# An adaLN transformer block on eight cores: the first norm's modulation by column tiles, and the loads and the order of chunk 1 around it

## The diff under test

- CA and SA leave USES. Their weights come as four column tiles of 128 columns each for both (512 KB a tile) into front_sb; each tile has its own product, copy, sum and columns, woven with chunk 0.
- Chunk 0 of x is loaded in two halves, each with its own statistics, root and norm.
- Both key tiles of chunk 0 are accumulated side by side, column tile by column tile.
- The loads are reordered. Before: condition, x 0, CA, SA, key weights, x 1, query weights, value weights, GA, x 2. After: half of x 0, condition, other half, tile 0, key weights, tiles 1 to 3, query weights, x 1, value weights, x 2, and GA behind the restacking of chunk 0.
- Chunk 1: statistics behind ("K", 0, 1), norm behind ("Q", 0, 0), turned behind ("V", 0, 1).
- The constant rows of the key stacks: GpSimd fills one group, ScalarE one at the start and eight pieces behind the uses of ONES_AT. own_row, used by the gates, is made later; there are fewer keep_clock products.

```diff
-USES = [("P", 0, CA), ("S", 0, CA), ("P", 0, SA), ("S", 0, SA), ("K", 0, 0), ("K", 0, 1), ("Q", 0, 0), ("V", 0, 0), ("V", 0, 1),
+USES = [("K", 0, 0), ("K", 0, 1), ("Q", 0, 0), ("V", 0, 0), ("V", 0, 1),
...
-TURN_X = (("V", 0, 0), ("V", 1, 0), ("K", 2, 1))
-SECOND_SPLIT = (("V", 0, 0), ("V", 1, 0), ("Q", 2, 0))
+TURN_X = (("V", 0, 1), ("V", 1, 0), ("K", 2, 1))
+SECOND_SPLIT = (("V", 0, 1), ("V", 1, 0), ("Q", 2, 0))
...
-STATS_AT = (None, ("V", 0, 0), ("V", 1, 0))
-NORM_AT = (("K", 1, 0), ("V", 1, 1))
+ONES_AT = [("Q", 0, 0), ("V", 0, 0), ("K", 1, 0), ("K", 1, 1), ("K", 2, 0), ("Q", 2, 0), ("V", 2, 0), ("V", 2, 1)]
+STATS_AT = (("K", 0, 1), ("V", 0, 1), ("V", 1, 0))
+NORM_AT = (("Q", 0, 0), ("K", 1, 0), ("V", 1, 1))
...
# SyncE
+        sp.dma_start(xin[:, 0, 0:CT // 2, :], x[0][:, 0:CT // 2, :]).then_inc(first_half_loaded, 16)
         sp.dma_start(cond_in[:, :, :], cT).then_inc(c_loaded, 16)
-        load_x(0)
-        load_mod(CA)
-        load_mod(SA)
+        sp.dma_start(xin[:, 0, CT // 2:CT, :], x[0][:, CT // 2:CT, :]).then_inc(x_loaded[0], 16)
+        load_front(0)
         load_w(KINDS.index("K"))
+        for jt in range(1, KT):
+            load_front(jt)
+        load_w(KINDS.index("Q"))
         load_x(1)
-        load_w(KINDS.index("Q"))
         load_w(KINDS.index("V"))
-        load_mod(GA)
         load_x(2)
         restack_keys(sp, 0, range(2))
         restack_queries(sp, 0, range(1))
+        load_mod(GA)
...
# TensorE
+        def front_partial(jt):
+            pe.wait_ge(front_loaded[jt], 16)
+            wait(pe, front_out, jt)
+            for kt in range(KT):
+                rows = slice(HD * kt, HD * (kt + 1))
+                mm = pe.matmul(M[rows, 0, 0:2 * P], cond[:, kt, :], front_sb[:, jt, kt, :], start=True, stop=True, tile_position=(0, HD * kt))
+            mm.then_inc(front_done, 1)
...
-        keep_clock(24, M[:, 0, 0:P])
+        keep_clock(18, A[:, 0, 0:P])
         pe.wait_ge(cond_ready, 1)
-        pe.wait_ge(selectors_ready, 2)
-        keep_clock(9, M[:, 0, 0:P])
+        pe.wait_ge(selectors_ready, 1)
+        keep_clock(6, A[:, 0, 0:P])
+        front_partial(0)
+        keep_clock(2, A[:, 0, 0:P])
+        front_sum(0)
+        keep_clock(4, A[:, 0, 0:P])
+        front_partial(1)
+        turn_x(0, range(KT))
+        front_sum(1)
+        pe.wait_ge(w_hi_ready[0], 1)
+        pe.wait_ge(w_lo_ready[0], 1)
+        first_keys_high(0)
+        front_partial(2)
+        first_keys_high(1)
+        front_sum(2)
+        front_partial(3)
+        first_keys_low(0)
+        front_sum(3)
+        first_keys_low(1)
+        first_keys_high(2)
+        first_keys_high(3)
+        first_keys_low(2)
+        first_keys_low(3)
...
# ScalarE
+        ones_rows(1, slice(0, HG))
...
-        for use in uses_of(0)[:4]:
-            evacuate(USE_AT[use])
+        front_piece(0)
         high_w(0)
-        split_x(0, range(KT))
+        front_piece(1)
+        split_x(0, range(2))
+        front_piece(2)
+        front_piece(3)
+        split_x(0, range(2, KT))
         high_w(1)
         high_w(2)
         for ch in range(NCH):
-            for use in uses_of(ch)[4 if ch == 0 else 0:]:
+            for use in uses_of(ch):
                 evacuate(USE_AT[use])
+                if use in ONES_AT:
+                    n = ONES_AT.index(use)
+                    ones_rows(NHG + n // HG, slice(n % HG, n % HG + 1))
...
# VectorE
+        halves = (range(CT // 2), range(CT // 2, CT))
+        for tiles in halves:
+            stats_x(0, tiles)
+        norm_x(0, halves[0])
+        front_columns(0)
+        norm_x(0, halves[1])
         low_w(0)
-        split_x(0)
+        front_columns(1)
+        high_x(0, 0)
+        high_x(0, 1)
+        low_x(0, 0)
+        low_x(0, 1)
+        front_columns(2)
+        front_columns(3)
+        high_x(0, 2)
+        high_x(0, 3)
+        low_x(0, 2)
+        low_x(0, 3)
         low_w(1)
```

More of the change, by code:

```diff
@@ L85 @@
              ("K", 3, 1): 2, ("V", 3, 0): 6, ("P", 3, CB): 2, ("V", 3, 1): 6, ("P", 3, SB): 2}
-TURN_X = (("V", 0, 0), ("V", 1, 0), ("K", 2, 1))
-SECOND_SPLIT = (("V", 0, 0), ("V", 1, 0), ("Q", 2, 0))
+TURN_X = (("V", 0, 1), ("V", 1, 0), ("K", 2, 1))
+SECOND_SPLIT = (("V", 0, 1), ("V", 1, 0), ("Q", 2, 0))
 VECTOR_SPLIT = 2
-STATS_AT = (None, ("V", 0, 0), ("V", 1, 0))
-NORM_AT = (("K", 1, 0), ("V", 1, 1))
+ONES_AT = [("Q", 0, 0), ("V", 0, 0), ("K", 1, 0), ("K", 1, 1), ("K", 2, 0), ("Q", 2, 0), ("V", 2, 0), ("V", 2, 1)]
+assert len(ONES_AT) == (NG - NHG) * HG
+STATS_AT = (("K", 0, 1), ("V", 0, 1), ("V", 1, 0))
+NORM_AT = (("Q", 0, 0), ("K", 1, 0), ("V", 1, 1))
 FIRST_TURN = ("K", 3, 0)
@@ L106, with build @@
 assert sum(ROUNDS_IN.values()) + sum(STEP_ROUNDS) == NG * ROUNDS
-def build(nc, x, cT, wmod, wq, wk, wv, wproj, bproj, wg, sg, wu, su, wd, sd, out):
+def build(nc, x, cT, wfront, wmod, wq, wk, wv, wproj, bproj, wg, sg, wu, su, wd, sd, out):
     base = (nc.sbuf_base + 31) // 32 * 32
@@ L157, in build @@
     wmod_sb, at_wmod = place("wmod_sb", [P, 2, KT, D], FP32)
+    front_sb, _ = place("front_sb", [P, KT, KT, 2 * P], FP32, at=at_wmod)
     probs, _ = place("probs", [P, PSLOTS, HG, OWN], FP32, at=at_wmod)
@@ L234, in build @@
     wmod_loaded = [sem(f"wmod_loaded{i}") for i in range(2)]
+    first_half_loaded = sem("first_half_loaded")
+    front_loaded = [sem(f"front_loaded{jt}") for jt in range(KT)]
+    front_done, front_out, front_summed, front_ready, own_row_ready = (sem(n) for n in (
+        "front_done", "front_out", "front_summed", "front_ready", "own_row_ready"))
     ffn_loaded = [sem(f"ffn_loaded{j}") for j in range(3)]
@@ L385, in load_x, with load_front @@
             sp.dma_start(xin[:, ch % 2, :, :], x[ch]).then_inc(x_loaded[ch % 2], 16)
+        def load_front(jt):
+            sp.dma_start(front_sb[:, jt, :, :], wfront[:, jt, :, :]).then_inc(front_loaded[jt], 16)
         def load_mod(n):
-            wait(sp, use_done, USE_AT[next(use for use in USES if use[0] == "P" and use[2] == n - 2)] + 1 if n >= 2 else 0)
-            sp.dma_start(wmod_sb[:, n % 2, :, :], wmod[n]).then_inc(wmod_loaded[n % 2], 16)
+            if n in (GA, GB):
+                sp.wait_ge(front_done, KT)
+            else:
+                sp.wait_ge(use_done, USE_AT[next(use for use in USES if use[0] == "P" and use[2] == n - 2)] + 1)
+            sp.dma_start(wmod_sb[:, n % 2, :, :], wmod[n - GA]).then_inc(wmod_loaded[n % 2], 16)
         def load_w(part):
             sp.dma_start(w_raw[:, part, :, :], (wk, wq, wv)[part]).then_inc(w_loaded[part], 16)
+        sp.dma_start(xin[:, 0, 0:CT // 2, :], x[0][:, 0:CT // 2, :]).then_inc(first_half_loaded, 16)
         sp.dma_start(cond_in[:, :, :], cT).then_inc(c_loaded, 16)
-        load_x(0)
-        load_mod(CA)
-        load_mod(SA)
+        sp.dma_start(xin[:, 0, CT // 2:CT, :], x[0][:, CT // 2:CT, :]).then_inc(x_loaded[0], 16)
+        load_front(0)
         load_w(KINDS.index("K"))
+        for jt in range(1, KT):
+            load_front(jt)
+        load_w(KINDS.index("Q"))
         load_x(1)
-        load_w(KINDS.index("Q"))
         load_w(KINDS.index("V"))
-        load_mod(GA)
         load_x(2)
@@ L451, in mod_partial, with front_sum, first_keys_high, first_keys_low @@
             return mm
+        def front_partial(jt):
[5 more added lines that the diff above has]
+            mm.then_inc(front_done, 1)
+        def front_sum(jt):
+            pe.wait_ge(front_out, jt + 1)
+            wait(pe, front_ready, jt)
+            for n in (CA, SA):
+                mm = pe.matmul(M[:, 1, n * B:(n + 1) * B], partial[:, n, jt * P:(jt + 1) * P], quarter[:, 0:B], start=True, stop=True)
+            mm.then_inc(front_summed, 1)
+        def first_keys_high(kt):
+            pe.wait_ge(hT_hi_ready, kt + 1)
+            for i in range(NHG):
+                for w in (w_hi, w_lo):
+                    pe.matmul(A[:, i, :], w[0][:, kt, i * P:(i + 1) * P], hT_hi[0][:, kt, :], start=(kt == 0 and w is w_hi), stop=False)
+        def first_keys_low(kt):
+            pe.wait_ge(hT_lo_ready, kt + 1)
+            for i in range(NHG):
+                mm = pe.matmul(A[:, i, :], w_hi[0][:, kt, i * P:(i + 1) * P], hT_lo[0][:, kt, :], start=False, stop=(kt == KT - 1))
+                if kt == KT - 1:
+                    mm.then_inc(use_done, 1)
         def mod_sum(n, bank):
             if n in (GA, GB):
+                pe.wait_ge(own_row_ready, 1)
                 return pe.matmul(bank, own_row[:, :], partial[:, n % 2, :], start=True, stop=True)
@@ L506, in project @@
             if kind == "P":
-                pe.wait_ge(wmod_loaded[i % 2], 16 * (i // 2 + 1))
+                pe.wait_ge(wmod_loaded[i % 2], 16 * (i // 2))
                 mm = mod_partial(i, bank)
@@ L518, in project @@
                 if kind == "K":
[L520 to L524, removed]
+                    keys_high(n, range(KT), rounds)
                     keys_low(n, rounds)
@@ L582, in scores @@
                 pe.wait_ge(mrow_ready, g + 1)
```

(97 more changed lines are left out.)

## What the kernel has to compute

```python
mod = (silu(c) @ wmod).reshape(2, 6, 1, -1)            # c: 2 x 512, wmod: 512 x 3072
sa, ca, ga, sb, cb, gb = (mod[:, i] for i in range(6))
ga, gb = (sign(g) * maximum(abs(g), 0.25) for g in (ga, gb))
h = layernorm(x) * (1 + ca) + sa                       # x: 2 x 1024 x 512
x = x + ga * attention(h, Wqkv, Wproj, bproj)          # 16 heads of 32; its "batch" is the other axis
h = layernorm(x) * (1 + cb) + sb
x = x + gb * ffn(h)                                    # 1408 hidden, integer weights with scales
```

## The kernel as it stood

| what | value |
|---|---|
| time, median of 3 runs | 201.24 us (199.84 to 201.78) |
| profiled execution: its own time, span of its slowest core | 199.78 us, 198.2 us |
| PE, DVE, ACT, POOL busy | 93%, 67%, 48%, 52% |
| granted TensorE clock, mean of each core | 0.992 to 1.000 |
| HBM read by the core | 22.82 MB |

### Profiler output for the unedited kernel

One profiled execution on the slowest core, in us unless ns is written; L12 is line 12 of the kernel. 1 busy time (PEld: TensorE's weight loads), 2 busy tenths in 40 slices (PEclk: granted clock), 3 DMA queues, 4 the chain that ended last, 5 costly groups with the idle time before them and its releaser, 6 DMA issues.

```text
span 198.2 us, 4467 instructions; the slowest of 8 cores (196.2 to 198.2 us)
## 1 busy us (share of the span) xinstructions
PE 185.0 (93%) x1418; PEld 146.5 (74%) x1418; DVE 133.6 (67%) x263; ACT 94.4 (48%) x139; POOL 103.3 (52%) x95
## 2 busy tenths in 40 slices
PE   5999799997999999999979999998999989999990
PEld 5977489987767998786846656665676779999980
DVE  5462995879978488597869997979963884111123
ACT  3954732431941662352478477665647054412320
POOL 7920059024570449049379889999963233222212
PEclk9999999999999999999999999999999999999999
DMA  4999967999968398999978810792000000000003
GB/s 49 309 323 318 337 256 170 226 184 329 250 169 322 71 235 176 251 302 318 241 207 269 200 25 2 261 324 107 3 0 5 0 2 3 0 0 5 0 0 112
DMA packets 8920, 31.53 MB, mean 159 GB/s; under 512 B 2112, under 2 KB 3648, under 8 KB 7104
## 3 DMA queue, kind: packets, MB, share of 16 engines
q1 hardware_dynamic: 6192, 24.39, 41.5%
q10 hardware_dynamic: 1680, 4.21, 7.1%
q0 software_dynamic: 1024, 2.62, 5.7%
HBM read 22.82 MB, written 0.52 MB: 118 GB/s over the span
## 4 chain that ended last, share of the span: by engine, by line
PE 72%; DVE 7%; issue 6%; DMA 5%; POOL 4%; ACT 3%; ACTq 1%; DVEq 0%; POOLq 0%
PE S L744 8%; PE A L603 7%; PE S L590 7%; PE M L655 5%; PE M L754 5%; PE A L485 5%; DMA k_stack<-stage 5%; PE M L561 5%; PE A L476 3%; PE A L619 3%; PE A L477 3%; PE A L478 3%; PE S L470 3%; PE A L496 3%; POOL hT_lo L1232 2%
## 5 line engine op out<-in xcount | busy, mean ns | idle before, releaser
L1002 DVE TENSOR_REDUCE half_max<-M 128x1 f32<-128x512 f32 x64 | 42.1, 687 | 12.1 <-PE M L561 11.1
L1281 POOL TENSOR_TENSOR psum<-probs 128x1024 f32<-128x1024 f32 x15 | 35.7, 2389 | 5.1 <-ACT probs L917 3.8
L917 ACT ACTIVATE probs<-S 128x1024 f32<-128x1024 f32 x32 | 31.2, 1024 | 13.9 <-PE S L590 12.2
L561 PE MATMUL M<-k_stack,q_stack 96*128 96x512 f32 x64 | 26.0, 427 | 2.8 <-DVE half_max L1002 1.7
L590 PEld LDWEIGHTS S<-q_stack,k_stack 104*128 104x128 f32 x128 | 16.6, 190 | 5.4 <-issue 5.2
L590 PE MATMUL S<-q_stack,k_stack 104*128 104x256 f32 x128 | 19.6, 293 | 0.7 <-ACT probs L917 0.6
L1081 DVE TENSOR_SCALAR_CACHE_REDUCE ffn_w_r<-ffn_int 128x704 fp32r<-128x704 uint32 x24 | 20.1, 880 | 0.0
L603 PE MATMUL A<-probs,v 128*32 128x256 f32 x256 | 18.4, 385 | 0.6 <-issue 0.6
L744 PEld LDWEIGHTS S<-xs,ffn_w_r 128*128 128x128 f32 x144 | 18.3, 190 | 0.6
L744 PE MATMUL S<-xs,ffn_w_r 128*128 128x256 f32 x144 | 18.6, 282 | 0.0
L476 PE MATMUL A<-w_hi,hT_lo 128*128 128x256 f32 x64 | 18.2, 284 | 0.0
(11 more groups left out here) (141 smaller groups left out, 385.3 us busy)
## 6 DMA issues: line engine op xcount, KB each, us to landing
wmod_sb<-wmod SPq DMA_DIRECT2D x6, 1024.0 KB, 10.7
xin<-x SPq DMA_DIRECT2D x4, 1024.0 KB, 8.7
k_stack<-stage SPq DMA_DIRECT2D x28, 128.0 KB, 4.9
ffn_int<-wg ACTq DMA_DIRECT2D x1, 2816.0 KB, 16.0
ffn_int<-wu SPq DMA_DIRECT2D x1, 2816.0 KB, 12.3
ffn_int<-wd SPq DMA_DIRECT2D x1, 2816.0 KB, 13.7
k_stack<-stage POOLq DMA_DIRECT2D x16, 128.0 KB, 4.8
wp_raw<-wproj SPq DMA_DIRECT2D x1, 1024.0 KB, 7.5
```

What stands on the lines that cost most here:

```text
L561: pe.matmul(M[:, n % 2, :], q_stack[b][0:STACK, hg, h, qt * P:(qt + 1) * P], k_stack[b][0:STACK, hg, h, half * BANK:(half + 1) * BANK], st ...
L917: nc.scalar.activation(probs[:, u % PSLOTS, :, :].rearrange("p h t -> p (h t)"), S[:, u % 2 * 2:u % 2 * 2 + 2, :].rearrange("p h t -> p (h ...
L1002: nc.vector.tensor_reduce(half_max[:, g, h, qt, half:half + 1], M[:, n % 2, :], AX.X, ALU.max).then_inc(max_done, 1)
L1281: nc.gpsimd.tensor_tensor(psum2[:, j % 2, :, :], probs[:, 2 * j % PSLOTS, :, :], probs[:, (2 * j + 1) % PSLOTS, :, :], ALU.add).then_inc(p ...
```

## A guess before measuring

Up to about 50 us a relay, not any one engine, was taken as the bound. Keys gain 1.2 us, the later turning costs 2.8, perhaps 0.5 returns: net about +1 us, predicted 202.2 us, range 199.3 to 204.3.

## Timing with the edit

Change in run time: +6.0%.

The changed kernel takes 212.72 us (median of 5 runs, 211.39 to 213.84) against 201.78 us, a ratio of 1.060 (95% interval 1.052 to 1.067): 6% slower. The forecast was 202.2 us. The spans of the single cores tell more than the slowest one: their mean over the compared runs is 197.3 us before and 207.4 us after, and the slowest core lies 1.7 us above that mean before and 4.4 us after. So the cores lost 10 us in the mean, and the slowest one 13.

What follows compares the result with a forecast made beforehand.

Steps and rivals of the forecast that it cites:

- the path: Up to about 50 us: a relay from chunk 0's projections to chunk 2's turning sets the time, so shifts pass along it.
- the first term: Chunk 0's key evacuation starts at about 24.5 us, not 25.64, and the query projection at about 26.2: 1.2 us gained.
- the turning behind the second value pair: Chunk 1 turned one value pair later: costs 2.8 us, less 1.2 gained, so turning and split come 1.6 us later.
- 0.5 us given back: Perhaps 0.5 us returns: keys reach their stacks sooner, and PE lacks the second pair ahead of chunk 1's keys.
- late fills of constant rows: ScalarE's eight late fills of 0.9 us, 7.12 us at the start before, should mostly fall into its idle time.
- keys complete near 22 us: Chunk 0's first key pair complete near 22 us, as four 512 KB column tiles replace 2 MB ahead of the key weights.
- The rival named for the other side: Value weights land two or three us sooner, or later maxima absorb the shift: 3 us gained, 198.2 us; faster 0.24.

## Looking back

### Why the prediction was wrong

The changed kernel took 6% more time, where a half per cent was forecast, for two main causes. First, the change made a small VectorE copy wait for GpSimd between the first keys and the queries: moving that copy alone away took the ratio from 1.060 to 1.032 and the mean span of the eight cores from 207.4 to 204.1 us. Second, chunk 1 is turned (transposed by TensorE) behind the second value pair, not the first: with the copy moved away and the keys on their old schedule, the split behind that turning still came 4.7 us late, and the mean span was 202.5 us against 197.3 us before.

- **Right: the path.** It said that the kernel up to 50 us is a relay from chunk 0's keys over chunk 1's turning and split to chunk 2's statistics, norm and turning, and that a shift of its start passes through. It did: on core 0, which kept full clock, the keys came 0.8 us late, the queries' evacuation 2.5, the turning of chunk 1 5.4, its split, chunk 2's statistics and chunk 2's turning 6.9 each, and the span was 5.6 us longer.
- **Wrong: the first term, a gain of 1.2 us at the keys' evacuation that passes on to the queries.** The forecast took the rounding of the value weights to be what ends last there, at 24.5 us, and queries at 26.2. The diff moves VectorE's small copy own_row (128x128 numbers, used later by the gates) to exactly that place. It took 2.37 us, because it started while a GpSimd instruction ran and ended 0.09 us after it; with GpSimd idle it takes 0.22 us. With that copy alone moved away, the pause of TensorE between keys and queries shrank from 3.35 to 1.68 us, and the ratio fell from 1.060 to 1.032: about 5.5 of 12 us of the kernel's time, the largest gain of the three edits tried alone on the changed kernel, and 3.3 of 10 us in the mean of the cores. The Trainium skill, page SBUF — State Buffer, section Who interferes with whom, says that a copy can take the port pair that VectorE shares with GpSimd, and that whichever issues second is blocked for the other's whole instruction; by that rule a copy issued beside GpSimd's 2.96 us split ends with it, and the trace agrees on all eight cores.
- **Wrong: the clock was left out.** The profile before showed full clock up to 150 us, and no term was kept for losing it. The pause of 3.35 us behind the keys was followed by a granted clock of 0.5 to 0.7, of the two levels 1.2 and 2.4 GHz, on five of eight cores; the other three had the same pause and kept theirs. Filling the pause with useless products, and changing nothing else, kept all eight at full clock there and gave 1% (2 us in the mean span), with intervals that still overlap a little. With own_row moved away the pause was half as long and these drops were gone, so I count this within its 5.5 us. The Trainium skill, page TensorE: Matmul & The Clock Gate, section HAM oscillation — how this bites in real kernels, describes a TensorE that waits for data, falls to half rate and starts its next products cold; the trace agrees on those five cores.
- **Mis-sized: the turning behind the second value pair.** Forecast 2.8 us, less 0.5 us given back. Where the keys were on time, chunk 1's split came 4.7 us late: 3.1 us at the turning itself, and 1.6 us more since ScalarE's four DMA sends of query rows came to stand ahead of the split as well. Two of the late fills of constant rows, which were forecast to fall mostly into ScalarE's idle time, take 1.05 us each near there, and one is in the chain of waits of core 0 for 0.85 us; what they cost was not tested. Nor was the turning's place measured alone: putting it back together with GA early and the rows ahead of the loads, with own_row early and the front's steps forward in both kernels, took the ratio from 1.034 to 1.023 and the mean span from 202.5 to 200.1 us.
- **Wrong: keys complete near 22 us.** The forecast took them to be complete when their tiles had come. On core 0, which kept full clock, the last tile had landed by about 17.1 us, but its product started at 20.8: product, copy, sum and columns of tiles 2 and 3 pass through three engines in turn and stood behind key products in TensorE's order, and the keys' evacuation started at 26.7 us. Bringing those steps forward made the keys 1.5 to 2 us earlier on most cores and the mean core 1.6 us faster, in two pairs of kernels; the slowest core gained 2.0 us in one pair and 0.3 us in the other, where it waited for its first loads.
- **The rival named for the other side** (value weights sooner, or late maxima that absorb the shift, 198.2 us) found no support in any run: the value weights landed at 23.4 us, as before.
- **Beyond the prediction:** the parts are tied together. Putting only the turning back gave 214.4 us, not less, since the query rows then land behind megabytes of loads: 8.2 to 10.6 us instead of 3.4 to 4.7 before. Only with own_row early, turning back, GA early, the front's steps forward and the rows ahead of the loads did the ratio come down to 1.023, with a mean span of 200.1 us. What keeps that kernel above the one before is not shown; its slower cores are mostly those whose first loads came late.

### What to carry to other kernels

Read every instruction that a diff moves, small ones too, for what its new neighbours on other engines do at that moment: a copy of 0.2 us cost the mean core 3.3 us and the whole kernel 5.5. Where a chain is paced by waits, price a longer pause of TensorE twice, once as wait and once as clock. And when an issue order changes, list what each later small transfer now shares the queue with before pricing the edit that moved it.

### What the runs showed of the hardware

- The copy of 128x128 floats on VectorE took 0.22 us with GpSimd idle, 2.37 us beside GpSimd's tensor operation and 3.43 us beside its fill, the last two each ending within 0.1 us of GpSimd's instruction; two statistics instructions (1.28 us) and a two-operand operation that reads PSUM (stage, 0.69 us), beside the same kind of GpSimd split in the kernel before, took no longer than without it (2.46 us for four, and 0.66 to 0.69 us).
- Four 64 KB transfers issued by ScalarE landed in 2.3 to 5.9 us (medians of single cores, but for one of 6.5) ahead of SyncE's 1 MB loads and in 7.4 to 11.2 us among two or three of them. The Trainium skill, page DMA: Bandwidth & Descriptors, section Issuing engines are not separate DMA queues, says that transfers of all issuers run on the same 16 engines and interleave; the trace agrees.
- The same first loads, from the same program, put the first keys at 26.7 us on one core and 31.9 on another of one run. Before the change the eight cores were within 0.6 us there (25.6 to 26.2).
